# Reordering self-attention and the hand-over to cross-attention in a decoder layer: bound, factors, first queries and first values

### What is the reference?

```python
x = _layernorm(x + _L0_attn_ref(x, ...))                       # softmax(q k / sqrt(8) + slope * dist) v
x = _layernorm(x + _L0_xattn_ref(x, ctx_1024, ctx_1024, mask_1x1xSxS2_ff0, ...))
x = _layernorm(x + _L0_ffn_ref(x, ...))                        # shared_out + sum of gated experts
```

### What was edited?

In self-attention TensorE does norms and scores of the second half ahead of the values of unit 2, VectorE sets the factors before the first bound and takes the second bound before the first inversion. ScalarE's first exponential waits for three memsets instead of seven. In the hand-over ScalarE evicts the first part of the cross queries (scale and scaled bias), TensorE projects the first third of keys after the first output product, and projects the last third of the first values after the first cross scores, into another bank, from which VectorE takes it.

```diff
                 scores(0)
                 value_projection(1)
-                value_projection(2)
                 norms(1)
                 scores(1)
+                value_projection(2)
+                spread_terms(1)
                 products(0)
-                spread_terms(1)
                 scores(2)
...
-                act.wait_ge(pads_set, PADS)
+                act.wait_ge(pads_set, 3)
...
                 dve.wait_ge(early_in, 16)
+                set_factors(dve)
                 bound_terms(dve, 0)
                 take_q(dve, 1)
                 take_bound(dve, 0)
-                set_factors(dve)
                 take_v(dve, 0)
                 take_v(dve, 1)
                 bound_terms(dve, 1)
+                take_bound(dve, 1)
                 invert_sums(dve, 0)
                 take_att(dve, 0)
-                take_bound(dve, 1)
                 take_v(dve, 2)
...
-            V0_BANK = (3, 5, 0)
+            V0_BANK = (3, 5, PROJ_BANK)
...
                 def early_v(n):
-                    if n == 2:
-                        pe.wait_ge(k0_ready, 1)
                     v_matmul(0, n, V0_BANK[n]).then_inc(early_done, 1)
...
-                early_k(0)
                 pe.wait_ge(first_sums.att_ready, 3)
                 first.multiply(0, PRODUCT_BANK[0])
+                early_k(0)
                 early_k(1)
                 early_k(2)
                 early_v(0)
...
                 project_q(0)
                 early_v(1)
-                early_v(2)
                 pe.wait_ge(terms_ready, 1)
                 sum_terms()
-                pe.wait_ge(v0_ready, NKC)
+                pe.wait_ge(v0_ready, 2)
...
                 scores(0, 0, None, 0)
                 pe.wait_ge(shift_ready, 1)
+                early_v(2)
+                pe.wait_ge(v0_ready, NKC)
                 first.turn(pe, 1, PROJ_BANK)
...
                 first.take_turned(act, 0, TURN_BANK)
+                act.wait_ge(q_bias_ready, 1)
+                act.wait_ge(q_projected, 1)
+                nc.scalar.activation(q_flat[:, 0:PART0], ps[:, Q_BANK[0], 0:PART0], ACT.Identity,
+                                     bias=q_bias[:, 0:1], scale=SCALE).then_inc(q_ready, 1)
                 first.norm.deviation(act, 1)
                 nc.scalar.activation(first_sums.warm[:, :], ones[:, 0:1], ACT.Exp)
-                for n in (1, 2):
-                    early_values(n)
+                early_values(1)
...
+                nc.vector.tensor_scalar(q_bias[:, :], bias[:, BQ2:BQ2 + 1], SCALE, None, ALU.mult)\
+                         .then_inc(q_bias_ready, 1)
                 dve.wait_ge(first_sums.residual_ready, 1)
...
                 first.take_product(dve, 1, PRODUCT_BANK[1])
-                take_q(0)
+                dve.wait_ge(q_ready, 1)
                 largest_q(0, FULL)
                 dve.wait_ge(qmax_ready, 1)
                 bound_terms(0)
                 take_bound(0, 0)
+                dve.wait_ge(early_done, 2 * NKC)
+                v_evacuate(nc.vector.tensor_copy, 0, 2, V0_BANK[2]).then_inc(v0_ready, 1)
                 first.norm.apply(dve, 1)
```

More of the change, by code:

```diff
@@ L1048, in cross_attention @@
             q_flat = q_t.rearrange("p b s -> p (b s)")
+            q_bias = own("q_bias2", [P, 1])
+            PART0 = PARTS_OF_X[0][1] * P
+            q_bias_ready = sem("q_bias_ready2")
             q_projected = sem("q_projected2")
```

### What does the profiler show before the change?

The page is one execution under the profiler, slowest core; times in us unless marked ns, Lnnn a source line. Parts: engine busy times, 40 slices in busy tenths (PEclk is TensorE's granted clock), DMA queues, the critical chain, the costliest instruction groups (busy, mean ns, idle before and its releaser), DMA issues.

```text
span 435.7 us, 17938 instructions
## 1 busy us (share of the span) xinstructions
PE 407.8 (94%) x8151; PEld 311.3 (71%) x8151; DVE 196.6 (45%) x475; ACT 255.0 (59%) x307; POOL 51.6 (12%) x63
## 2 busy tenths in 40 slices
PE   6778699999999999999999999999998999999992
PEld 2455366776776776686677677674778989999991
DVE  0779375355355355445445445523584511111114
ACT  3343755677767767766776776774477325444450
POOL 5430000000000000000000001110050024222002
PEclk9999899999999999999999999999999999999997
DMA  7600202202202201211210220022000021111001
GB/s 228 180 3 4 72 2 75 74 4 74 76 3 74 75 10 68 74 26 52 74 64 12 75 74 3 3 74 77 3 0 2 2 96 50 48 50 50 0 2 49
DMA packets 7103, 21.54 MB, mean 49 GB/s; under 512 B 1145, under 2 KB 3458, under 8 KB 7026
## 3 DMA queue, kind: packets, MB, share of 16 engines
q1 hardware_dynamic: 7026, 20.37, 14.5%
HBM read 19.91 MB, written 0.46 MB: 47 GB/s over the span
## 4 chain that ended last, share of the span: by engine, by line
PE 79%; issue 7%; DVE 7%; ACT 3%; DMA 1%; POOL 1%; SPq 0%; POOLq 0%; ACTq 0%; DVEq 0%
PE ps L1152 20%; PE ps L1168 17%; PE ps L1013 10%; PE ps L1004 9%; PE ps L1903 9%; PE ps L1883 6%; PE ps L881 3%; ACT probs L1338 2%; PE ps L712 1%; ACT hid L758 1%; DVE xt L903 1%; DMA contexts_or_experts<-in_experts 1%; PE ps L1182 1%; PE ps L674 1%; PE ps L655 1%
## 5 line engine op out<-in xcount | busy, mean ns | idle before, releaser
L1338 ACT ACTIVATE probs<-ps,shift 125x896 f32<-125x896 f32 x192 | 179.5, 1005 | 83.8 <-PE ps L1152 83.8
L1152 PE MATMUL ps<-q_own,k_t 32*125 32x224 f32 x1536 | 93.4, 370 | 3.2 <-ACT probs L1338 2.5
L1152 PEld LDWEIGHTS ps<-q_own,k_t 32*125 32x125 f32 x1536 | 65.0, 181 | 39.8 <-ACT probs L1338 29.8
L1168 PEld LDWEIGHTS ps<-probs,values 125*32 125x32 f32 x3072 | 75.4, 110 | 21.0 <-issue 15.2
L1168 PE MATMUL ps<-probs,values 125*32 125x168 f32 (+1 forms) x3072 | 86.4, 261 | 0.2 <-ACT probs L1338 0.2
L1970 ACT ACTIVATE hid<-ps,b 128x512 f32<-128x512 f32 (+1 forms) x72 | 42.8, 636 | 47.9 <-PE ps L1883 47.9
L1903 PE MATMUL ps<-contexts_or_experts,hid 128*128 128x128 f32 x504 | 59.3, 275 | 2.2 <-DVE acc L2068 1.8
L1903 PEld LDWEIGHTS ps<-contexts_or_experts,hid 128*128 128x128 f32 x504 | 58.4, 192 | 3.1 <-issue 2.0
L1013 PE MATMUL ps<-wts,contexts_or_experts 128*32 128x128 f32 (+1 forms) x1536 | 51.0, 273 | 0.6 <-DVE shift L1373 0.6
L1023 DVE COPY values<-ps 125x512 f32<-125x512 f32 x45 | 31.1, 692 | 44.6 <-PE ps L1013 43.7
L1004 PE MATMUL ps<-contexts_or_experts,wts 128*32 128x500 f32 x384 | 49.3, 587 | 0.0
(11 more groups left out here) (151 smaller groups left out, 229.4 us busy)
## 6 DMA issues: line engine op xcount, KB each, us to landing
contexts_or_experts<-in_ctx_t SPq DMA_DIRECT2D x16, 750.0 KB, 4.4
contexts_or_experts<-in_experts SPq DMA_DIRECT2D x9, 512.0 KB, 3.3
x_and_y_cross<-in_mask SPq DMA_DIRECT2D x1, 656.2 KB, 12.6
const<-in_constants SPq DMA_DIRECT2D x1, 580.0 KB, 13.2
xt<-in_x_t SPq DMA_DIRECT2D x2, 224.0 KB, 2.7
xn<-in_x SPq DMA_DIRECT2D x1, 448.0 KB, 7.1
wts<-in_w_t SPq DMA_DIRECT2D x1, 384.0 KB, 4.8
out<-x_and_y_cross SPq DMA_DIRECT2D x1, 256.0 KB, 3.4
```

The source lines that it names most:

```text
L1152: last = nc.tensor.matmul(ps[0:KW, bank, at:at + GW], k_t[u][rows_, t * KW:(t + 1) * KW], q_own[u][rows_, :, :].rearrange("p h s -> p (h s ...
L1168: last = nc.tensor.matmul(ps[32 * g:32 * g + 32, OUT_BANK, at:at + w], values[u][0:KW, t, VC * h:VC * h + 32], probs[j % 2][0:KW, bank, fi ...
L1338: nc.scalar.activation(probs[j % 2][0:KW, 2 * pair:2 * pair + 2, :], ps[0:KW, 2 * pair:2 * pair + 2, 0:2 * GW], ACT.Exp, bias=shift[u][0:K ...
```

### How long did it take before?

| | us |
|---|---|
| median of 3 runs (lowest, highest) | 436.34 (435.65, 436.56) |
| profiled execution, its own time | 437.01 |
| span in its trace | 435.7 |
| PE busy | 407.8 (94%) |
| ACT busy | 255.0 (59%) |
| DVE busy | 196.6 (45%) |
| POOL busy | 51.6 (12%) |
| VectorE's copy of one third of a sequence's values (x45), mean | 0.692 |

### What did the forecast say?

From about 50 us TensorE was taken as the limit (407.8 of 435.7 us busy). Terms -3.4, -0.5 and +2.5 sum to -1.4 us, less a little for the clock, giving 435.1 us, range 433.3 to 436.9.

### What happened to the run time?

Slower: a run takes 0.53% more time than it did.

The changed kernel takes 437.66 us (median of 20 runs, 435.67 to 439.89) beside 435.75 us of the kernel before (20 runs, 433.58 to 437.56). The ratio is 1.0053, with a 95% interval of 1.0037 to 1.0068: slower by about 1.9 to 2.3 us. The profiled execution of the changed kernel was its longest (439.89 us, span 438.6); that of before took 437.01 us (span 435.7). So the two traces differ by 2.9 us, one more than the medians.

A forecast was written before the change was run, and what follows sets the result against it.

The forecast's parts named there:

- self-attention (3): Self-attention stage: with factors set early and second norms from 15.6 us, it should end 3.0 to 3.9 us sooner (-3.4).
- the clock (4): Hand-over: the longer pause lowers TensorE's clock, already 0.50 at 52 to 54 us, costing only "a little" of the gain.
- the second exponential would come about 2.5 us later: Hand-over: products, copy and normalisation in a line move it from 2.45 to about 4.9 us after the scores' start.
- scores would gain 0.5 us in the hand-over: First cross scores: ScalarE takes queries sooner, then one block of values instead of two (1.05 us); about 0.5 us gained.
- The waits on factors and bound: Self-attention: second key norms from 15.6 instead of 18.15 us, third exponential about 22.3 instead of 25.92 after its 4.01 wait.
- TensorE's own work would set the pace: Self-attention after the third exponential (about 22.3 us): TensorE's products (1.95 us) and scores (1.1) set the pace.
- the gaps of issue: Self-attention: gaps of instruction issue decide where in 3.0 to 3.9 us the gain falls.
- the strongest way to the other side: Whole kernel: self-attention gives only 2 us, longer pause doubles the half-clock stretch; 437.6 us; chance of slower 0.14.

### Why was the prediction wrong?

The main cause of the slower kernel is the third block of the first values, moved behind the first cross scores. With that one move undone and the rest of the change kept, the kernel took 433.89 us instead of 437.66, and 435.91 us for the kernel before. The move costs twice. It puts products, copy and normalisation in a line ahead of the second exponential (2.5 us), and TensorE's waits around that line leave it longer at half clock: with these waits filled by matmuls whose result nobody reads, the kernel took 435.25 us.

The forecast of 435.1 us started from 436.34, the median of three runs; over 20 runs the kernel before takes 435.75. The change was put at -1.2 us and measured at +1.9. Two terms of the sum failed, self-attention (3) and the clock (4).

1. **That the second exponential would come about 2.5 us later, relative to the first cross scores: right.** From scores to second exponential it was 2.45 us before. It was 4.96 us both with only the hand-over part of the change and with the whole change and TensorE's waits filled, 2.51 more. That the size fits so well is in part luck. Copy and normalisation were put at 1.8 us up to the transposes and took 1.30, as these start behind the first of three normalisations; transposes and their copy were left about 0.7 us and took 1.17. In the changed kernel's trace the line was 6.51; the other 1.55 us are scores and third block at half clock, 0.68 and 0.85 us longer.

2. **That scores would gain 0.5 us in the hand-over: right, a little small.** From the first queries' projection to the scores it was 46.12 - 41.27 = 4.85 us before and 43.82 - 39.72 = 4.10 after, 0.75 us. With the queries on ScalarE it was 4.59 with two value blocks copied ahead of the scores and 4.11 with one, so of this about 0.5 us is the one copy less on ScalarE.

3. **That self-attention would end 3.0 to 3.9 us sooner: wrong in size, by more than half.** The self-attention part alone brought 1.3 us, and the last products end 1.4 us sooner. The waits on factors and bound went as forecast (third exponential 3.05 us sooner). The failed step was that from there on TensorE's own work would set the pace, with the gaps of issue a detail. They became the limit. From the second query norms to the last products, TensorE waited 3.80 us for other engines before the change (1.66 + 1.47 + 0.47 + 0.20) and 0.20 after: 3.6 us were won, as forecast. But it paused for "issue" 0.66 and 0.42 us before, and 1.06, 1.00 and 1.01 us after. Within two groups of matmuls stand two shorter pauses more, by the groups' lengths 0.34 us before (1.03 instead of 0.69) and 0.42 after (1.39 instead of 0.97). That is 1.42 and 3.49 us, 2.07 lost. The 1.01 us stand in front of the same matmuls as the 0.66 before (the last 26 of 64 scores of the last unit), the 1.00 and the 0.34 in the same 16 value projections. How much is lost varies: in the trace with VectorE's normalisation turned ahead of its copy, and self-attention as in the changed kernel, the pauses sum to 2.39 us, and the last products end 21.69 us after the first norms instead of 22.51.

4. **That the clock would take "a little": wrong, and as large a miss.** With the four pauses filled by matmuls that do nothing the kernel fell from 437.66 to 435.25 us, so low clock costs the changed kernel about 2.4 us. A part of it was there before the change: the stretch from the first sequence's next scores (49.65) to the second unit's scores took 6.41 us, and 4.83 at full clock with the third block put back, 1.6 us less. In the trace half clock lasts from 52 to 58 us instead of 52 to 54, and a first fall between 44 and 48 us slowed scores and third block. The prediction had the longer stretch at half clock, but as the strongest way to the other side, at 437.6 us, and not in its sum. That this figure lies beside the measured one is partly luck. It went with self-attention held back by VectorE's inversions, and behind the second norms no wait of TensorE in that stage is for VectorE in the changed kernel's trace.

Put in order, by the two traces, up to the second unit's scores: self-attention -1.5 us (from the first norms), from there to the queries' projection -0.1, to the scores -0.75, the line +2.5, half clock within it +1.55, half clock behind it (51.39 or 49.65 up to the scores of the second unit: 7.54 instead of 6.41 us) +1.1. That is +2.8 of the 2.9 us. The forecast had -3.4, -0.5, +2.5. By this sum either miss alone would have left a kernel about as fast as before, and both together make it slower. In the medians the change is 1 us less than in the traces: the other terms sum to 0.15 us, so the clock would be about 1.8 us there (1.9 less 0.15), an estimate, as only one execution was traced and that was the slowest of 20.

### What carries over to other kernels?

Work moved behind the first consumer saves its time only if what follows it isn't waiting too: here 0.5 us before the scores was paid with 2.5 us behind them, since an in-order engine held the second exponential behind a copy that waited at the end of the new line. Where TensorE is the limit afterwards, price a new pause in front of it twice, once for its length and once for the clock that the rows around similar pauses show. And a stage of many small matmuls didn't run as fast as their sum when its waits were taken away: here 127 or 128 of them took 3.3 to 4.0 us from one pause of issue to the next. The "issue" rows of the kernel before (3.97 us between two of them) showed the rate.

### What did the runs show of the hardware?

**Instructions came late.** In the kernel after, each pause of issue lies behind one packet of the instruction queue. The transfers of 25.0 to 25.5 us in that trace (share of the DMA engines in 40 slices, then the queue with its packets, MB and share):

```profile
DMA  0000000000000000000000000009000000000000
q8 instruction: 1, 0.02, 15.3%
```

It stands in the 28th slice, at 25.3 us, and TensorE goes on at 28.18 us. A packet at 22.0 us stands likewise ahead of the matmuls of 24.20, and one between 18.0 and 18.5 ahead of those of 20.87. The pauses are evenly spaced in the program: from the first to the second TensorE runs 57 + 64 + 7 = 128 matmuls, from the second to the third 9 + 16 + 64 + 38 = 127, each with its weight load, and the pauses end 3.33 and 3.98 us apart. In the kernel before the two at 29.33 and 33.30 are 127 matmuls and 3.97 us apart. In all five traces with the new order of self-attention these distances are 3.3 to 4.0 us.

The Trainium skill, "Runtime: NRT & Kernel Launch", Instruction fetch mechanics, says that an engine fetches its instructions in blocks of 16 KiB and that a crossing is "mostly hidden"; the 0.02 MB agree with the first, the pauses of 1.0 us, if they are waits for such blocks, do not with the second, in this stage of small matmuls (64 of the scores' take 1.13 us). That the fetch is what the pauses wait for was read from the traces and not tested.

**One program's runs differ, and the mean clock with them.** The 27 runs of the kernel before on one chip lie between 433.41 and 436.93 us. Its seven fastest (up to 434.88) have a mean granted clock of 0.993 or 0.994, its other 20 (435.20 and more) 0.985 to 0.993. The changed kernel's runs spread over 4.2 us, those up to 436.23 at 0.992, those from 438.9 at 0.982 or 0.983. But the clock isn't all of it. With TensorE's waits filled, 12 runs at 0.992 to 0.995 still lie between 434.22 and 436.42 us, and in the seven traces TensorE's first norms start anywhere from 8.79 to 10.34 us, and at 10.29 and 9.80 in the kernel before and the one with the hand-over part alone, whose programs are the same up to there. So two traces of one execution each can differ by as much as the change itself, and a stage is better compared from its own start.
